# Wide attention: another order of VectorE, ScalarE and TensorE around the context, and other banks for the last three transposes

## The edit

Four edits. In each round VectorE takes the maximum of pair `j + 2`, then the low parts of context `j`, then the subtraction. ScalarE evicts the second projection ahead of the exponential. The last three pairs, not only the last, are transposed into banks 0 and 1, and wait for all projections to be kept instead of for the low parts of the context. In the last three rounds TensorE adds the output of pair `j - 1` ahead of the value products of pair `j`.

```diff
--- before.py
+++ after.py
@@ -1577,7 +1577,9 @@
             return slice(half * HALF, (half + 1) * HALF)
 
         def turn_bank(j):
-            return 0 if j == NP1 - 1 else 2
+            return 0 if j >= LAST else 2
+
+        LAST = NP1 - 3
 
         @block.sync
         def _(sp):
@@ -1688,8 +1690,10 @@
             def turn(j):
                 s = j % 2
                 pe.wait_ge(probs_done, j + 1)
-                if j == NP1 - 1:
+                if j >= LAST:
                     pe.wait_ge(qk_kept, 4 * NP1)
+                    if j > LAST:
+                        pe.wait_ge(turned_kept, 2 * j)
                 elif j:
                     pe.wait_ge(ctx_low, 2 * j)
                 pe.wait_ge(v_kept, NT * (1 + j // GROUP))
@@ -1761,8 +1765,10 @@
                     project(j + 3, 0)
                 if j + 2 < NP1:
                     scores(j + 2)
+                if j >= LAST:
+                    output(j - 1)
                 values(j)
-                if j:
+                if 0 < j < LAST:
                     output(j - 1)
                 if j + 3 < NP1:
                     project(j + 3, 1)
@@ -1833,20 +1839,27 @@
                 if j + 3 < NP1:
                     keep_qk(j + 3, 0)
                 context_high(j)
+                if j + 3 < NP1:
+                    keep_qk(j + 3, 1)
                 if j + 2 < NP1:
                     exponentials(j + 2)
-                if j + 3 < NP1:
-                    keep_qk(j + 3, 1)
             act.wait_ge(out_done, 2 * NP1 - 1)
             act.activation(outT[:, cols(0)], psum[:, 6, :], ACT.Copy).then_inc(out_kept, 1)
 
         @block.vector
         def _(dve):
+            def scores_of():
+                return psum[:, 4:6, :].rearrange("p b (t k) -> p b t k", k=S)
+
+            def largest(j):
+                s = j % 2
+                dve.wait_ge(scores_done, j + 1)
+                sc = scores_of()
+                dve.tensor_reduce(mx[:, s, :].rearrange("p (b t) -> p b t", b=2), sc, AX, ALU.max).then_inc(max_done, 1)
+
             def centre(j):
                 s = j % 2
-                dve.wait_ge(scores_done, j + 1)
-                sc = psum[:, 4:6, :].rearrange("p b (t k) -> p b t k", k=S)
-                dve.tensor_reduce(mx[:, s, :].rearrange("p (b t) -> p b t", b=2), sc, AX, ALU.max).then_inc(max_done, 1)
+                sc = scores_of()
                 dve.wait_ge(max_done, j + 1)
                 if j >= 2:
                     dve.wait_ge(turned, 2 * j - 2)
@@ -1879,13 +1892,15 @@
                         .then_inc(ctx_low, 1)
 
             for j in range(2):
+                largest(j)
                 centre(j)
                 invert(j)
             for j in range(NP1):
                 if j + 2 < NP1:
-                    centre(j + 2)
+                    largest(j + 2)
                 context_low(j)
                 if j + 2 < NP1:
+                    centre(j + 2)
                     invert(j + 2)
             dve.wait_ge(out_done, 2 * NP1)
             dve.tensor_copy(outT[:, cols(1)], psum[:, 7, :]).then_inc(second_kept, 1)
```

## What the kernel has to compute

```python
def _L1_attn_ref(inputs, w_qkv, w_o):
    B, P, D = (8, 128, 128)
    H, N = (16, 64)
    proj = jnp.einsum('bpv,havn->bhapn', inputs, w_qkv)
    q, k, v = proj[:, :, 0], proj[:, :, 1], proj[:, :, 2]
    scores = jnp.einsum('bhqn,bhkn->bhqk', q, k) * scale
    attn = jax.nn.softmax(scores, axis=-1)
    out = jnp.einsum('bhqk,bhkn->bhqn', attn, v)
    ...
    return jnp.einsum('bpi,ij->bpj', concat, w_o)

x = _layernorm(x + _L1_attn_ref(x, L1_attn_w_qkv, L1_attn_w_o), axis=-1)
```

## Baseline

| what | before |
|---|---|
| median time | 475.84 us |
| profiled execution's own time | 473.13 us |
| its span | 471.2 us |
| mean granted TensorE clock, share of full speed | 0.974 |
| PE busy | 410.1 us, 87% |
| DVE busy | 340.2 us, 72% |
| ACT busy | 293.6 us, 62% |
| POOL busy | 187.9 us, 40% |
| maximum of a pair (L1849, DVE), mean of 8 | 1.22 us |
| subtraction of a pair (L1854, DVE), mean of 8 | 1.22 us |
| exponential of a pair (L1796, ACT), mean of 8 | 1.06 us |
| sum of a pair (L1860, DVE), mean of 8 | 1.22 us |
| reciprocal (L1864, DVE), mean of 8 | 0.25 us |

### Its profile

One profiled execution on the slowest core, in us unless ns is written; L12 is line 12 of the kernel. 1 busy time (PEld: TensorE's weight loads), 2 busy tenths in 40 slices (PEclk: granted clock), 3 DMA queues, 4 the chain that ended last, 5 costly groups with the idle time before them and its releaser, 6 DMA issues. The chain is left out here.

```text
span 471.2 us, 10783 instructions
## 1 busy us (share of the span) xinstructions
PE 410.1 (87%) x4183; PEld 279.1 (59%) x4183; DVE 340.2 (72%) x748; ACT 293.6 (62%) x541; POOL 187.9 (40%) x152
## 2 busy tenths in 40 slices
PE   5999888988946767989997789899989889999992
PEld 2466326565633554777776536645657668888871
DVE  4488798667977975557546669887876777777776
ACT  1788586639937663776764469548866646656550
POOL 5662394544313702373513274256210115455411
PEclk9999999999997789999999999999999999999996
DMA  3741000000000001200000300000000132231101
GB/s 112 199 122 26 0 0 3 0 2 1 3 1 1 0 1 23 58 3 19 23 9 2 100 4 3 1 1 3 3 2 0 52 136 96 96 94 46 45 0 46
DMA packets 23373, 15.74 MB, mean 33 GB/s; under 512 B 9541, under 2 KB 22042, under 8 KB 23322
## 3 DMA queue, kind: packets, MB, share of 16 engines
q1 hardware_dynamic: 22488, 14.69, 10.6%
q10 hardware_dynamic: 834, 0.37, 0.3%
HBM read 14.49 MB, written 0.56 MB: 32 GB/s over the span
## 5 line engine op out<-in xcount | busy, mean ns | idle before, releaser
L382 POOL TENSOR_TENSOR Kx<-KT,head_of 128x1024 f32<-128x1024 f32 x32 | 60.4, 1896 | 41.0 <-PE psum L848 26.0
L713 DVE TENSOR_REDUCE mx<-psum 128x16 f32<-128x1024 f32 x32 | 39.1, 1223 | 23.3 <-PE psum L848 23.1
L2125 DVE TENSOR_TENSOR psum<-psum,sg 128x512 f32<-128x512 f32 x48 | 33.4, 699 | 26.5 <-PE psum L1518 16.1
L2083 ACT ACTIVATE sg<-psum 128x512 f32<-128x512 f32 x48 | 28.3, 595 | 25.5 <-PE psum L1518 25.3
L600 ACT ACTIVATE Pr<-Pr 128x512 f32<-128x512 f32 x64 | 36.8, 624 | 6.1 <-DVE Pr L722 4.6
L1516 PE MATMUL psum<-XH,WH 128*128 128x512 f32 x96 | 38.5, 401 | 1.4 <-DVE PL L2129 1.0
L1517 PE MATMUL psum<-XL,WH 128*128 128x512 f32 x96 | 37.9, 395 | 0.0
L1518 PE MATMUL psum<-XH,WL 128*128 128x512 f32 x96 | 37.9, 395 | 0.0
L614 ACT ACTIVATE PT<-psum 128x512 f32<-128x512 f32 x64 | 34.7, 595 | 1.9 <-PE psum L872 0.4
L872 PE MATMUL psum<-identf,Pr 128*128 128x128 f32 x256 | 33.9, 275 | 1.9 <-ACT Pr L600 1.2
L848 PE MATMUL psum<-Kx,QT 64*64 64x512 f32 x256 | 34.6, 614 | 0.9 <-ACT QT L364 0.9
(11 more groups left out here) (349 smaller groups left out, 1051.1 us busy)
## 6 DMA issues: line engine op xcount, KB each, us to landing
weight<-routing_rows SPq DMA_DIRECT2D x8, 512.0 KB, 4.4
We<-in_L_ffn_wg_dram SPq DMA_DIRECT2D x8, 192.0 KB, 2.4
We<-in_L_ffn_wu_dram SPq DMA_DIRECT2D x8, 192.0 KB, 2.5
We<-in_L_ffn_wd_dram SPq DMA_DIRECT2D x8, 192.0 KB, 4.0
QKr<-in_L_attn_w_qkv_dram SPq DMA_DIRECT2D x32, 32.0 KB, 1.8
ffw<-in_L_attn_ff_w_dram SPq DMA_DIRECT2D x2, 256.0 KB, 3.2
C<-in_ctx_dram SPq DMA_DIRECT2D x1, 512.0 KB, 4.6
bw<-in_L_ffn_w_dram SPq DMA_DIRECT2D x2, 256.0 KB, 4.0
```

Source lines behind the costliest of these rows:

```text
L382: return pool.tensor_tensor(ch["Kx"][:, t % 2, :, :], ch["KT"][:, tile_cols(t)].unsqueeze(1).to_broadcast([P, 8, P]), ch["head_of"][:, :]. ...
L713: dve.tensor_reduce(mx[:, s, :], scores_of(s), AX, ALU.max).then_inc(max_done, 1)
L2125: dve.tensor_tensor(psum[:, HC + c, :], psum[:, HC + c, :], sg[:, c, :], ALU.mult).then_inc(prod_done, 1)
```

## Timing with the edit

The kernel now needs 0.59% more time.

The changed kernel is slower: 476.74 us against 474.42 us (medians of 20 runs each). The medians differ by 2.32 us and the means of the same runs by 2.72 us; the ratio with its 95% interval is 1.0059 (1.0043 to 1.0075), about 2.8 us. (The time before given above is the median of the first 3 of those 20 runs.)

The account below looks back on a forecast made before the run. TensorE's order was taken to bound the wide stage, and at its end the round through ScalarE and VectorE. Terms -0.9 + 0.8 + 2.2 + 0.75 = +2.85 us gave 478.7 us, range 476.4 to 480.6.

Parts of the forecast that it names:

- Main cause: Last pair: its subtraction, now behind the low parts, ends near 254.8 us, 3.9 us later, delaying what follows.
- From the transpose of pair 4 to the last one: End of the wide stage: the last transpose starts at 258.9 us, not 256.68 us, +2.2 us.
- The wait of transpose 5 for the kept projection: Pair five: its transpose waits about 0.7 us for the last kept projection; its value products end near 251.5 us.
- The first rounds: Second transpose: low parts ahead of the subtraction give back a wait, -0.9 us.
- nothing between there and the value projections of the second group: Between the second transpose and these projections: no gain or loss, since TensorE is full.
- The value projections: Second group: the exponential, behind the kept projection, ends later, and so does the first eviction, +0.8 us.
- the last term of the sum: Last round: the output product ahead of the last value products, hidden before, adds some 0.75 us.
- The way to the other side: Last rounds: freed transposes and outputs in gaps save some 2 us, late subtraction still in time; 474.0 us; faster: chance 0.10.

## Afterwards

### Why the prediction was right in its time, and which of its terms missed

The change was forecast to cost 2.85 us, 478.7 us against the 475.84 us then known, for one main reason: the subtraction of the last pair, moved behind the low parts of context 5, comes too late, and with it all that follows. Measured: 476.74 us against 474.42 us in more runs, 2.3 us between the medians and 2.8 us by the ratio (0.59%, interval 0.43 to 0.75%). The range of 476.4 to 480.6 us holds the time, near its lower end, mainly because the kernel before came out 1.4 us lower in 20 runs than in the first 3.

**Main cause, as forecast.** In the changed kernel the last pair's subtraction waits for value products that themselves stand behind an output product. Its exponential holds up ScalarE, so the transposed pair 6 is kept late, and the last transpose is late. The chain came as forecast: on the time axis of the kernel before (shifted by 1.22 us, the difference at the transpose of pair 4) the subtraction ended at 254.9 us, the multiplication at 258.8 us, and the last transpose began at 258.85 us; the forecast had 254.8, 258.8 and 258.9 us. With this subtraction alone put back, the changed kernel is 0.1% over the kernel before (interval -0.09 to 0.29%) instead of 0.59%. With this subtraction alone moved, the kernel before gets 0.34% slower (0.09 to 0.59%). Both edits work on one and the same stretch, from the transpose of pair 6 to that of pair 7: putting it back takes 7.13 us to 5.02 us, moving it takes 4.39 us to 6.96 us. In the second case 1.34 us of the 2.57 us are the wait for the late eviction, and 1.23 us go with TensorE's clock, which fell about a microsecond after that wait had ended. VectorE and ScalarE work through their lists in order, so an instruction that is ready waits behind one that is not: the eviction of pair 6 started at 254.69 us, 3.1 us after its transpose was done. The Trainium skill, PSUM — Partial Sum Buffer, "Engine vs sequencer instructions", calls these queues strict FIFO (first in, first out); the trace agrees, as this eviction did not overtake the exponential.

**From the transpose of pair 4 to the last one: forecast +2.2 us, measured +2.17 us** (17.87 to 20.04 us). The wait of transpose 5 for the kept projection was put at 0.7 us and took 0.76 us (7.39 to 8.15 us). The next transpose, free of the context's banks, gained 1.33 us (6.09 to 4.76 us), and the last one, with the late subtraction, took 2.74 us more (4.39 to 7.13 us). With the banks and the output order changed but the subtraction early, that last stretch was 5.02 us, so 2.11 us of the 2.74 us are the subtraction's.

**The first rounds: forecast -0.9 us, measured -0.84 us** at the second transpose (7.37 to 6.53 us after the first). But the forecast then put nothing between there and the value projections of the second group, as TensorE is full, and that missed: about half of the gain is gone by then. From the first transpose to these projections it took 29.90 to 30.23 us in the four profiles with VectorE's and ScalarE's new order and 30.13 to 30.79 us in the four with the old one, means of 30.09 and 30.47 us. What took the other half was not found; TensorE's wait for GpSimd's probabilities at the fourth transpose grew only from 0.30 to 0.42 us.

**The value projections: forecast +0.8 us, measured +0.67 us** (from the first value projection to the transpose of pair 4: 7.36 and 7.37 us before, 8.02 to 8.04 us in all four kernels with ScalarE's new order, 7.37 to 7.38 us in the two others with the old one).

**The step that failed most is the last term of the sum:** that the output product ahead of the last value products adds some 0.75 us, since it had been hidden. It added 2.10 us (5.28 to 7.38 us from last transpose to last product). With the banks and the output order of TensorE alone changed it is 1.75 us (5.28 to 7.03 us): the output product cannot start before the low parts of context 6 are there, so it fills no gap, and both, wait and product, stand ahead of the value products, 3.58 us after the transpose instead of 1.77 us. The other 0.35 us go with TensorE's clock, which the forecast did not have: 0.50 for about 3.4 us, with the transpose taking 1.97 instead of 1.04 us.

**Why the total fits all the same.** First transpose to last product grew by 4.87 us against the first profile of the kernel before and 4.29 us against the second, more than the 2.8 us of the whole. One thing that lies between was seen: in the second profile of the kernel before the clock fell behind the stage, and the next one took 1.7 us longer. Those two profiles add up: -0.4 us (a stage that starts earlier), +4.3, -1.7 gives the 2.2 us between the spans of 472.1 and 474.3 us. So the agreement of 2.85 with 2.8 us is partly luck: one term of the stage was too small, the gain of another was too large, and there were losses of the kernel before outside the stage that were not known.

The same gap between stage and whole stands in other kernels. With the banks and the output order alone changed, the last product came 2.25 us later, but the whole only 0.06% (-0.1 to 0.23%), or 0.3 us; with only the last subtraction put back, 2.53 us later and the whole 0.1%. The mean granted clocks of the single runs tell a part of it: 12 of 35 runs of the kernel before had 0.968 or 0.969 and took 475.4 us on average, the other 23 took 474.0 us, while all 24 runs of those two kernels lay between 0.972 and 0.976. If the kernels with a part of the change are spared this loss, it explains about 0.5 us (an estimate, 12/35 of 1.4 us); where in those runs the clock was low isn't recorded, and the rest stays open.

In the stage the two halves of the change nearly add up: VectorE's and ScalarE's order alone makes it 3.07 us longer, TensorE's banks and output order alone 2.25 us, both 4.87 us. In the time of the whole they don't: 0.19% (0.0 to 0.38%) and 0.06%, 0.25% together and not 0.59%. The intervals leave it open how much of that is more than chance.

**The way to the other side** that was named, transposes free of the context's banks and outputs in the gaps taking away 2 us, exists in its first half (the 1.33 us above) and is paid back in the same rounds: by the 0.76 us that transpose 5 waits, by the late subtraction and by the output products that filled no gap.

### What to carry to other kernels

An order that is good in the steady rounds has to be read again for the last ones: there a product that came early now comes late, and whatever was put behind it in an in-order engine's list moves onto the path, with all that stands behind it there. Before an independent piece of work is put into a gap, ask when its own data arrive; a fill that has to wait is no fill. And compare several profiles stretch by stretch: where the order of work alone set a stretch, two profiles of one kernel agreed here within 0.07 us (7.36 and 7.37 us, 4.39 and 4.38 us), so that what moves with the execution (the start of the stage, the clock) is told from what the edit did.

### What was seen of the hardware

TensorE's clock fell in the last rounds of exactly the four kernels in which the last subtraction is late. Its mean in the four microseconds from 257 us was 0.57 in the changed kernel, 0.61 with VectorE's and ScalarE's order alone, 0.59 in the changed kernel with the last output product put back, and 0.81 with the last subtraction alone moved, where the fall came at 255 us. In the three kernels in which it is early it was 1.00 (four profiles). No single wait of TensorE ahead of one of these four falls was over 2.08 us; after the change the waits were 1.10 and 1.48 us, and one of 0.67 us in which the clock fell. The clock there has two levels, 1.00 and 0.50, and values between are stretches that hold both; the Trainium skill, TensorE: Matmul & The Clock Gate, "What's actually happening", has the same two states.

How long it stays down is not always the same. In four of the five falls seen in this stage and just behind it, it was about 3.4 us: in the changed kernel, where the output product came directly behind the slow transpose, in the two kernels with only the late subtraction or only VectorE's and ScalarE's order, and behind the stage in the second profile of the kernel before. It was about 6.8 us with the last value products behind the slow transpose, for which TensorE first waited 0.69 us more. This last order was to save over a microsecond of waiting, and by the middle values it came out 0.2% slower instead (0.80 against 0.59% over the kernel before, intervals overlapping between 0.55 and 0.75%). The mean clock of all its 12 runs, 0.965 to 0.969, is not above the lowest of the 20 runs of the changed kernel. That it is the order, and nothing else, that kept the clock down is not shown: no run kept the clock up by other means.
